# A two-layer decoder on eight cores: row-tiled cross attention, a new order of calls, residuals by identity products

## The edit

The diff is over 2,600 lines, since nearly every function is cut into smaller calls. What it does:

- Each core stores 128 of its row's 512 tokens (`own`), in place of all. All steps up to the losses are still computed for the whole row on each core. Base, down and up products are made for the own 128 tokens only. GpSimd picks them out of `X` and `xnT` with a 0/1 vector. The middle layer is made for all eight experts (four products of two experts each) and then scaled by the selector, in place of selecting weights.
- Cross attention makes one query projection and one copy (`qx`). Maxima and scores are float32 products of 32 rows, one strip for each group, into four banks. The shift is a float32r product of `less_head` with the transposed maxima. The 308 head-keys are split in 128, 128 and 52; the 52 of two groups share a bank. Reductions take two groups in one instruction.
- The residual is added in PSUM: a product of the identity with `X` starts the output bank, and statistics and normalisation read PSUM. VectorE writes `X` back, with the next bias row, in `keep_stream`.
- `linear_values` alternates the two chunks of a pair, whose operands stand in the two 64-row halves.
- The gate weights are folded at the start. The window outputs are copied half by ScalarE and half by VectorE.
- The first pack comes in three transfers, and the identity is made on GpSimd.
- All lists of calls are in a new order, and 16 more products of zeros (`keep_warm`) stand in TensorE's list behind the start.

```diff
-            sp.dma_start(packs["a"][0][:, 0:first], d["pack_a"][:, 0:first]).then_inc(pack_in["a"], 16)
-            sp.dma_start(packs["a"][0][:, first:], d["pack_a"][:, first:]).then_inc(tables_in, 16)
...
+            load_x(0)
+            load_a(0, heads, pack_in["a"])
+            load_x(1)
+            load_a(heads, tables, heads_in)
+            load_a(tables, width, tables_in)
...
-            for b in HALVES:
-                sp.wait_ge(x_new[b], 6)
-                sp.dma_start(out[T * b:T * (b + 1)].rearrange("(c p) e -> p c e", p=P), X[b][:, :, :]).then_inc(stored, 16)
-            sp.wait_ge(stored, 16 * NB)
+            sp.wait_ge(x_ready, 1)
+            sp.dma_start(out, x_out[:, :]).then_inc(stored, 16)
...
+            def own_of_xT(b):
+                pool.wait_ge(xnT_done[b], X_LN[LN_F1])
+                weigh_own(b, xT_parts, xnT[b][:, NOW].rearrange("p (c t) -> p c t", c=NC), own_xT)
+                for n in range(NC * b + (1 - b), NC * b + NC):
+                    add_own(xT_own, xT_parts, n, own_xT)
...
+            def cross_query(b, l):
+                act.wait_ge(xq_ps[b], l + 1)
+                act.activation(qx[b][:, :], bank[b][0][:, 0:T], ACT.Identity, bias=w("b", f"bq{l}")).then_inc(xq_done[b], 1)
...
-            def add_to_x(b, i, count):
-                dve.wait_ge(out_ps[b], count)
-                dve.tensor_tensor(X[b][:, :, :], X[b][:, :, :], by_block(bank[b][i]), ALU.add).then_inc(x_new[b], 1)
...
+            def keep_stream(b, ln):
+                dve.wait_ge(out_ps[b], NC * ADDED[ln])
+                if ln == LN_ATT1:
+                    dve.tensor_copy(X[b][:, :, :], stream(b, ln)).then_inc(x_new[b], 1)
+                else:
+                    if ln == LN_X0:
+                        dve.wait_ge(rows_in, 16)
+                    elif ln == LN_X1:
+                        dve.wait_ge(bv_added, 1)
+                    dve.tensor_tensor(X[b][:, :, :], stream(b, ln),
+                                      rows[:, ROW_OF[ln], :].unsqueeze(1).broadcast_to([P, NC, P]), ALU.add
+                                      ).then_inc(x_new[b], 1)
...
+            def middle(p):
+                dve.wait_ge(down_ps, 1)
+                dve.tensor_scalar(mids[:, p, :], bank[1][2][:, tok(p)], w("e", "b_down")[:, p:p + 1], 0.0, ALU.add, ALU.max
+                                  ).then_inc(mid_dve, 1)
+            def keep_chosen():
+                dve.wait_ge(mid_dve, len(DVE_PAIRS))
                 dve.wait_ge(picked, CHOSEN)
+                for p in DVE_PAIRS:
+                    dve.tensor_scalar(mids_s[:, p, :], mids[:, p, :], chosen[:, p:p + 1], None, ALU.mult).then_inc(kept_dve, 1)
+            def add_experts():
...
+            def residual(b, ln, c):
...
+                if ADDED[ln] > 1:
+                    pe.wait_ge(x_new[b], ADDED[ln] - 1)
+                pe.matmul(out_block(b, ln, c), ident, X[b][:, c, :], start=True, stop=False, skip_group_check=True)
+            def output(b, ln, c, weights):
+                pe.matmul(out_block(b, ln, c), oT[b][:, tok(c)], weights, start=False, stop=True, skip_group_check=True
+                          ).then_inc(out_ps[b], 1)
...
+            def cross_project(b, l):
+                pe.wait_ge(pack_in["b"], 16)
+                project(b, (LN_X0, LN_X1)[l], w("b", f"wq{l}"), bank[b][0][:, 0:T]).then_inc(xq_ps[b], 1)
+            def maxima_scores(b, l, c, i):
+                pe.wait_ge(xq_done[b], l + 1)
+                pe.wait_ge(vx_done[l], K_DONE if l else KEYS_DONE)
+                if c:
+                    pe.wait_ge(xa_max[b], 2 * NC * l + i + 1)
+                else:
+                    pe.wait_ge(x_new[b], (1, 4)[l])
+                pair = range(2 * i, 2 * i + 2)
+                if l:
+                    for g in pair:
+                        pe.matmul(bank[b][g][:, 0:GK], ones_b[WIN * g:WIN * g + 1, :],
+                                  mask_row[WIN * g:WIN * g + 1, :, :].rearrange("o r s -> o (r s)"), start=True, stop=False,
+                                  skip_group_check=True)
+                for g in pair:
+                    group = slice(WIN * g, WIN * (g + 1))
+                    mm = pe.matmul(bank[b][g][:, 0:GK], qx[b][group, tok(c)],
+                                   k_heads[l][group, :, :].rearrange("p h s -> p (h s)"), start=(l == 0), stop=True,
+                                   skip_group_check=True)
+                mm.then_inc(xa_ps[b], 1)
...
+            def cross_scores(b, l, r):
+                pe.wait_ge(vx_done[0], LESS_DONE)
+                pe.wait_ge(sT_done[b], l + 1)
                 for g in range(NG):
+                    group = slice(WIN * g, WIN * (g + 1))
+                    pe.matmul(halves(bank[b][g])[:, r, :], less_head[group, r, :], shiftT[b][group, :],
+                              start=True, stop=False, skip_group_check=True)
                 for g in range(NG):
+                    group = slice(WIN * g, WIN * (g + 1))
+                    mm = pe.matmul(halves(bank[b][g])[:, r, :],
+                                   k_heads[l][group, :, :].rearrange("p h s -> p (h s)")[:, P * r:P * (r + 1)],
+                                   qx[b][group, :], start=False, stop=True, skip_group_check=True)
+                    if r and g % 2:
+                        mm.then_inc(xs_ps[b], 1)
...
-            def cross_project(b, l, groups):
-                for g in groups:
-                    project(b, (LN_X0, LN_X1)[l], w("b", f"wq{l}")[:, tok(g)], bank[b][g][:, 0:T]).then_inc(xq_ps[b], 1)
...
                 for i in range(4):
                     for g in range(4):
                         h = 4 * g + i
-                        mm = pe.matmul(dst[WIN * g:WIN * (g + 1), :], v_heads[b][r, n // 2, h, :],
-                                       causal_p[b][r, n // 2, CH * h:CH * (h + 1)],
-                                       start=(before[0] < 0 and i == 0), stop=(i == 3), skip_group_check=True)
-                if n == NCH - 1:
+                        for odd in range(2):
+                            r = slice(CH * odd, CH * odd + CH)
+                            mm = pe.matmul(dst[odd][WIN * g:WIN * (g + 1), :], v_heads[b][r, m, h, :],
+                                           causal_p[b][r, m, CH * h:CH * (h + 1)],
+                                           start=(before_chunk(b, 2 * m + odd)[0] < 0 and i == 0), stop=(i == 3),
+                                           skip_group_check=True)
...
+            def own_down():
+                pe.wait_ge(own_xT, OWN)
+                pe.wait_ge(enc_done[1], NC)
+                pe.wait_ge(x_new[1], ADDED[LN_F1])
+                for p in (*ACT_PAIRS, *DVE_PAIRS):
+                    mm = pe.matmul(bank[1][1 if p in ACT_PAIRS else 2][:, tok(p)], w("e", "w_down")[:, tok(p)], xT_own[:, :],
+                                   start=True, stop=True)
+                mm.then_inc(down_ps, 1)
+            def own_base():
+                pe.matmul(bank[1][3][:, 0:P], xT_own[:, :], w("e", "w_base"), start=True, stop=False, skip_group_check=True)
+            def own_up():
+                pe.wait_ge(picked, CHOSEN)
+                pe.matmul(bank[1][3][:, 0:P], chosen[0:NE, NP:NP + 1].broadcast_to([NE, P]), b_up[:, :],
+                          start=False, stop=False, skip_group_check=True)
+                for n, p in enumerate((*DVE_PAIRS, *ACT_PAIRS)):
+                    if p in DVE_PAIRS:
+                        pe.wait_ge(kept_dve, DVE_PAIRS.index(p) + 1)
+                    else:
+                        pe.wait_ge(kept_act, ACT_PAIRS.index(p) + 1)
+                    mm = pe.matmul(bank[1][3][:, 0:P], mids_s[:, p, :], w("e", "w_up")[:, tok(p)], start=False,
+                                   stop=(n == NP - 1), skip_group_check=True)
+                mm.then_inc(up_ps, 1)
```

More of the change, by code:

```diff
@@ new lines, in gram @@
+            def gram(b, c):
+                pe.wait_ge(x_one[b], 1)
+                if b and c == 0:
+                    pe.wait_ge(gram_done[0], 2)
+                elif c == 0:
+                    pe.wait_ge(x_new[0], ADDED[LN_F1])
+                pe.wait_ge(enc_done[b], c + 1)
+                begin, end = (b, c) == (0, 0), (b, c) == (NB - 1, NC - 1)
+                for a in range(2):
+                    mm = pe.matmul(bank[0][(2, 0)[a]][:, 0:GR], hx[b][:, c, GR * a:GR * a + P],
+                                   hx[b][:, c, P * a:P * a + GR], start=begin, stop=end,
+                                   skip_group_check=True)
+                    if c == NC - 1:
+                        mm.then_inc(gram_done[b], 1)
@@ L1706, in constants, with same, less @@
             & (rows[None, :] // 8 % 2 == i)).astype(f32) for i in range(2)]
-    same = np.concatenate([(rows < part(r)[1] - part(r)[0])[:, None]
-                           & ((part(r)[0] + rows)[:, None] // S2 == np.arange(WIN)[None, :] // HD) for r in range(NR)], 1)
+    def same(row_head):
```

(16 more changed lines are left out.)

1683 lines of the change are left out of this document (921 added, 762 removed).

## The computation

```python
# x: (2, 512, 128) f32; ctx: (2, 77, 128); 16 heads of 8; every sublayer reads layernorm(x)
x = x + L0_attn(ln(x))        # window of 32 keys, 4 key heads, RMS norm, rotary, softmax, pair mix, Wo
x = x + L0_xattn(ln(x), ctx)  # softmax over 77 context tokens, 16 heads
x = x + L0_ffn(ln(x))         # 128 -> 512, gelu, -> 128
x = x + L1_attn(ln(x))        # linear attention: silu, rotary, causal, sigmoid gate, norm, Wo
x = x + L1_xattn(ln(x), ctx, mask)
x = x + L1_ffn(ln(x))
# _L1_ffn_ref, for each batch row (8 experts, h 32 wide, adapters 64 wide):
base = einsum('btd,de->bte', x, W_base) + b_base
h = relu(einsum('btd,ndh->nbth', x, W_enc) + b_enc)
recon = einsum('nbth,nhd->nbtd', h, W_dec) + b_dec
losses = mean((recon - x[None]) ** 2, axis=(2, 3)); top1 = argmin(losses, axis=0)
adp = connected_idx[top1]
mid = relu(einsum('btd,bdr->btr', x, W_down[adp]) + b_down[adp])
return base + einsum('btr,brd->btd', mid, W_up[adp]) + b_up[adp]
```

## Baseline

| | us |
|---|---|
| timed runs | 162.33 and 170.21, median 166.27 |
| the profiled execution, its own time | 161.91 |
| span of its slowest core (core 2) | 160.1 |
| span of its fastest core (core 0) | 153.6 |

### Its profile

One profiled execution on the slowest core, in us unless ns is written; L12 is line 12 of the kernel. 1 busy time (PEld: TensorE's weight loads), 2 busy tenths in 40 slices (PEclk: granted clock), 3 DMA queues, 4 the chain that ended last, 5 costly groups with the idle time before them and its releaser, 6 DMA issues.

```text
span 160.1 us, 3236 instructions; the slowest of 8 cores (153.6 to 160.1 us)
## 1 busy us (share of the span) xinstructions
PE 136.5 (85%) x1292; PEld 96.9 (61%) x1294; DVE 92.7 (58%) x266; ACT 78.3 (49%) x177; POOL 19.5 (12%) x51
## 2 busy tenths in 40 slices
PE   6999999888399999987885989969489999997292
PEld 2376858567276567876653668857368564475262
DVE  1439994948848673587577433266947525321852
ACT  3235292693358689794877001145157795131020
POOL 8300000010060010100055300010010001100400
PEclk9999999999959999999999555555956999569755
DMA  4899930000000000000000000000000000000002
GB/s 84 237 308 327 348 82 4 4 2 0 0 0 4 0 0 0 4 0 0 0 0 6 0 4 4 0 0 0 0 4 0 0 0 4 0 0 0 0 4 66
DMA packets 2737, 5.99 MB, mean 37 GB/s; under 512 B 464, under 2 KB 1633, under 8 KB 2594
## 3 DMA queue, kind: packets, MB, share of 16 engines
q1 hardware_dynamic: 2722, 5.78, 11.9%
HBM read 5.52 MB, written 0.26 MB: 36 GB/s over the span
## 4 chain that ended last, share of the span: by engine, by line
PE 70%; DVE 15%; ACT 10%; issue 3%; POOL 0%; DVEq 0%; ACTq 0%; POOLq 0%
PE bank L1149 12%; PE bank L1433 5%; PE bank L1321 5%; PE bank L1342 4%; PE bank L1134 4%; PE bank L1489 3%; DVE shift L847 3%; PE bank L1330 3%; PE bank L1153 3%; PE bank L1144 3%; PE bank L1212 2%; PE bank L1299 2%; PE bank L1429 2%; ACT oT_raw L512 2%; PE bank L1412 2%
## 5 line engine op out<-in xcount | busy, mean ns | idle before, releaser
L360 POOL TENSOR_TENSOR X<-X,rows 128x256 f32<-128x256 f32 x8 | 5.8, 724 | 102.3 <-DVE xn L723 81.9
L416 ACT ACTIVATE lnv<-mv,eps 128x2 f32<-128x2 f32 x14 | 4.1, 295 | 24.1 <-DVE mv L718 24.1
L1149 PE MATMUL bank<-xnT_row,pack_b 128*128 128x256 f32 x32 | 12.6, 563 | 1.8 <-ACT xnT_row L429 1.7
L847 DVE TENSOR_REDUCE shift<-bank 128x4 f32<-128x308 f32 x32 | 12.9, 468 | 1.2 <-PE bank L1299 1.1
L838 DVE SCALAR_TENSOR_TENSOR q_stack<-bank,pack_b,q_stack 32x256 fp32r<-32x256 f32 x16 | 7.4, 476 | 9.1 <-ACT q_stack L487 9.1
L728 DVE TENSOR_TENSOR X<-X,bank 128x256 f32<-128x256 f32 x12 | 5.0, 420 | 12.7 <-PE bank L1153 8.9
L1149 PEld LDWEIGHTS bank<-xnT_row,pack_b 128*128 128x128 f32 x32 | 8.8, 288 | 4.6 <-issue 2.9
L1321 PE MATMUL bank<-q_stack,k_stack 100*103 100x256 f32 (+1 forms) x48 | 10.7, 331 | 0.0
L487 ACT ACTIVATE q_stack<-bank,pack_b 128x256 fp32r<-128x256 f32 x16 | 7.4, 474 | 5.0 <-PE bank L1149 5.0
L1321 PEld LDWEIGHTS bank<-q_stack,k_stack 100*103 100x103 f32 (+1 forms) x48 | 7.3, 187 | 3.6 <-ACT probs L500 1.5
L1144 PE MATMUL bank<-pack_a,xn 128*128 128x128 f32 x24 | 6.6, 356 | 2.9 <-DVE xn L723 2.8
(11 more groups left out here) (202 smaller groups left out, 289.1 us busy)
## 6 DMA issues: line engine op xcount, KB each, us to landing
pack_b<-in_pack_b SPq DMA_DIRECT2D x1, 1272.5 KB, 11.9
pack_e<-in_pack_e SPq DMA_DIRECT2D x1, 782.0 KB, 14.8
pack_a<-in_pack_a SPq DMA_DIRECT2D x1, 709.5 KB, 7.6
pack_c<-in_pack_c SPq DMA_DIRECT2D x1, 514.0 KB, 10.2
pack_d<-in_pack_d SPq DMA_DIRECT2D x1, 481.0 KB, 11.6
pack_a<-in_pack_a SPq DMA_DIRECT2D x1, 400.0 KB, 5.0
pack_m<-in_pack_m SPq DMA_DIRECT2D x1, 328.0 KB, 8.2
w_up<-in_w_up SPq DMA_DIRECT2D x1, 260.0 KB
```

What stands on the lines that cost most here:

```text
L847: dve.tensor_reduce(shift[b][:, c, g, 0:GH], bank[b][g][:, 0:GK].rearrange("p (h k) -> p h k", k=S2), AX.X, ALU.max).then_inc(xa_max[b], 1)
L1149: return pe.matmul(target, weights, xnT[b][:, NOW], start=True, stop=True)
```

## On the chip

Change in run time: -17.0%.

| | before | changed |
|---|---|---|
| median of all runs | 161.86 us (10 runs) | 133.02 us (11 runs) |
| ratio, 95% interval | | 0.830 (0.827 to 0.834) |
| spans of the eight cores, profiled | 153.6 to 160.1 | 129.6 to 130.9 |
| granted clock, mean | 0.841 to 0.907 | 0.995 to 1.000 |

The account below looks back on a forecast made before the run. No engine alone bounds it: a chain of waits, mostly TensorE, partly at half clock. 160.1 less 34.4 gives 125.7; plus 1.7 switches, 3.3 dip and 1.8 around the span, 132.5, rounded up to 133 us; range 126 to 143.

Parts of the forecast that it names:

- one dip of the clock: Added to the walk: one fall of the granted clock in the gaps the norms still leave, +3.3 us.
- rival (e): No dip of the clock anywhere: 127 us; chance 0.04.
- first cross attention and FFN: Half 1's transposes to last gelu: fewer projections and key copies, against dearer scores, identity and warming products; -1.8 us.
- linear attention: Last gelu to second projection: chunks in pairs at full clock, gate weights folded early, residual additions gone; -7.8 us.
- The opening: Start to first transposes: 14 warming products still stand ahead on the slowest core, identity on GpSimd hidden under them; 0.
- The first stage: Up to half 1's transposes: window values and outputs earlier, less key setup, no residual addition; -4.8 us.
- The second cross attention: To the Gram end: halved projections, both norms before the maxima, encoder work at full clock; -13.3 us.
- The end: From the choice on: own 128 tokens only, middle layers made beside the choice, one store; -6.7 us.
- (a): Norm gaps not filled, half clock from the linear attention on as in the slowest core before: 142 us; chance 0.15.
- (b): New order locks the halves together, VectorE's longer list delays reductions, maxima start 3 us late: 145 us; chance 0.10.
- (c): Strips of maxima and scores don't overlap, groups of four cost 1.97 instead of 0.60: 166 us; chance 0.03.
- (d): Stages after the first aren't bound by what was removed; time stays within 2%; chance 0.03.

Follow-up runs that it names:

- before_keep: The kernel before with 32 products of zeros put where TensorE waited, nothing else changed; 151.3 us.

## Looking back

### Why the prediction was right, and where it wasn't

The walk is the sum without drag of the prediction, stage by stage. The last column is core 7 of before_keep, with its 32 products of zeros in it. It is an upper bound for the kernel before at full clock, and what is called clock below is a lower one.

| stage, us | before | walk | after | before at full clock |
|---|---|---|---|---|
| to half 1's transposes | 44.05 | 39.2 | 40.04 | 45.09 |
| to the last gelu | 26.46 | 24.7 | 26.03 | 25.14 |
| to the second projection | 36.02 | 28.2 | 29.32 | 30.49 |
| to the Gram end | 40.81 | 27.5 | 28.56 | 34.06 |
| end | 12.76 | 6.1 | 6.95 | 11.12 |
| span | 160.1 | 125.7 | 130.9 | 145.9 |

**The total and the marks.** Every stage came out 0.8 to 1.4 us over the walk, 5.2 in all. The sum had set 5.0 beside the walk, as 1.7 for switches between forms and 3.3 for one dip of the clock. **The dip is the step that failed**: there is none, the clock is 1.00 in every stage but the last (0.93). What stands in its place is 3.5 us more of work and waits than the sum took for switches. So the 133 owes its closeness to luck: it is two errors of about the same size with opposite signs, and rival (e), no dip, is what happened to the clock but not to the time.

**Where the walk gave too much.** In the first cross attention and FFN it took 1.8 off and 0.4 came; at equal clock that stage is 0.9 longer than before. The mark has moved against the work: with half 1's transposes early, TensorE makes 22 records of maxima behind them (3.25 us), not 8 (1.9). And the maxima, scores, shifts and masks together keep TensorE busy for 23.5 us (the sum of their groups, which overlap in part), against 19.0 in the kernel before at full clock. The one query projection in place of four saves it 5.3 us (7.9 to 2.6), so on TensorE the strips gain only together with the one projection that serves all four of them. Four maxima products took 0.80 where 0.60 was taken, up to 1.6 us over the eight such groups; four score products took about 0.60. In the linear attention 5.5 of the 6.7 us that came are clock, as the working said, and 1.2 is not; the walk had 2.3 for that. The order of the chunk pairs is worth about 0.7 at most.

**What held.** The opening: the transposes start at 7.17 in both the earlier trace rows, the identity costs GpSimd 0.29 us, and with 9 products in place of 14 the start is bound by TensorE's speed, not by the transfer. The first stage: 4.0 of 4.8. The second cross attention: 12.3 of 13.3, of which the clock is 6.75 (40.81 - 34.06), near the 6.8 that halved projections (3.6) and encoder work (3.2) had been given. The end: 5.8 of 6.7, of which 1.6 are clock; of the 4.2 left the tokens are 1.2 and the selection of weights most of the rest, where the working had named both. VectorE as next in line for the maxima: borne out, for about 1 us.

**The rivals.** (a), the clock stays low, had 142: without the 16 products it was 141.6, so this was a neighbour, held off by edits that compute nothing. Its place was only partly right: on the slowest core the clock fell for about 17 us in the second cross attention and 7 in the first, and not over the linear attention. (b), the order, had 145: one piece of the old order gave 140.3, about 3 us of it through the waits that the order makes and 4 through the clock. In the changed kernel itself no stage came out late by the 3 us that (b) had. (c), strips in series, had 166; one strip for all gave 197.7, and what its price left out is the clock, up to 43 us. (d), within 2%, is out by 27 us.

**Not settled.** The 3.5 us over the sum were not taken apart by a run; the maxima groups are up to 1.6 of them. That switches of form cost 0.14 us each was not tested, and neither was the order of the second cross attention, for which the walk had 3.8.

### What to carry to other kernels

Where the granted clock of the kernel before is below 1, first fill TensorE's waits with products of zeros and measure that: here ten lines gave 11.7 us where the whole change gave 28.8, and only then do the other parts of a change have a price. In a kernel that sits at full clock, price a new wait of TensorE not by its length but by what the stretch behind it costs at half clock: an edit that opened 0.8 us of waiting cost 3.7, of which about 1 came without the clock, and one that opened 1.8 cost 7, of which about 3 did. Work on TensorE that runs in such a wait, like the identity products here, can be free, and leaving it out can make the kernel slower.

### What the runs showed of the hardware

- The clock can fall while TensorE is never idle: in the run with one strip it went from 1.00 to 0.66 and 0.50 behind 40 us, with 2.00 us of 2.00 busy in each window from 36 on, in products of 32 rows one after another. In four strips the same products kept 1.00 in the changed kernel. What in those products lets it fall was not tested.
- Cores of one execution differ in it: with the same wait of 0.82 us two cores fell to 0.50 and ended 3 to 4 us behind the other six, which kept the clock.
- At the start the records run at half speed under a granted clock of 1.00: with 14 products of zeros until these end near 7.2, with 9 and a gap of 0.56 us until the first eight projection records are through near 10.4, with 10 and 2 and no gap until 6.9.
